# Two-layer graph network: the neighbour weight applied to each block in the normalisation stage, and output blocks finished inside the gather stage

### Which function is being tuned?

```python
# x (6250, 512); 100000 edges src -> dst, sorted by dst; all fp32
def L0(x, weight, bias, row=src, col=dst, edge_weight):
    support = x @ weight
    msgs = edge_weight[:, None] * support[col]
    return segment_sum(msgs, row, 6250) + bias

def L1(x, src, dst, W_self, W_neigh, b):
    agg = segment_sum(x[src], dst, 6250)
    deg = segment_sum(ones, dst, 6250)
    h_neigh = agg / maximum(deg, 1)[:, None]
    return relu(x @ W_self.T + h_neigh @ W_neigh.T + b)

x = layernorm(x + L0(x, ...))     # called x1 below
x = layernorm(x + L1(x, ...))
```

### Which lines change?

W_neigh is applied to a row of x1 before rows are summed, not to the sums. In the normalisation stage each normalised block is transposed and multiplied by W_neigh on TensorE, and the product z is stored to HBM beside x1; W_neigh is loaded when the products of layer 0 are done. The gather stage fetches rows of z in place of x1. There is no final stage: `end_of(b)` gives the group after which block b is taken to be complete, and the transposes, the W_self product, the division, the sum, the normalisation and the store of that block are placed between the groups around it. Blocks 47 and 48 end past the last group (`TAIL`) and are done after the loop, one after the other. The W_self product stays in PSUM until it is used, so it is no longer stored to HBM and loaded again. A flag, `any_late`, is computed from the destinations; were a group to add to a block after its planned end, another branch would be taken. The order of the gathers, the selection matrices and group sums are otherwise as before. Declarations, and some waits of removed code, are left out of the diff.

```diff
 EARLY = 6
 EVERY = 3
 ROOM = 4
+XIN = 3
+LAG = 2
...
         def sup_before(G):
             return min(BLOCKS, EARLY + (0 if G < 2 else (G - 2) // EVERY + 1))
+        def end_of(b):
+            G = 0
+            while G * G * BLOCKS < (b + 1) * GROUPS * GROUPS:
+                G += 1
+            return G + LAG
+        def ending(G):
+            return [b for b in range(BLOCKS) if end_of(b) == G]
+        TAIL = [b for b in range(BLOCKS) if end_of(b) >= GROUPS]
         def all_stored(eng, d, rings):
...
                 sp.wait_ge(sup_done, s - XT + 1)
                 sp.dma_start(xt_in_t[:, s % XT, :, :], xt[:, s, :, :]).then_inc(xt_in[s % XT], 16)
+            sp.wait_ge(sup_done, BLOCKS)
+            sp.dma_start(w_a[:], w_neigh.rearrange("(k p) n -> p k n", p=P)).then_inc(wn_in, 16)
             sp.wait_ge(flag_ready, 1)
             wide = general(sp)
...
                 for k in range(ACCS):
                     sp.dma_start(accs[:, q, k * D:(k + 1) * D], acc_tensors[k][i * P:(i + 1) * P, :]).then_inc(accs_in[q], 16)
                 if i == ROOM:
-                    sp.dma_start(w_a[:], w_neigh.rearrange("(k p) n -> p k n", p=P)).then_inc(wn_in, 16)
                     sp.dma_start(w_s, w_self.rearrange("(k p) n -> p k n", p=P)).then_inc(ws_in, 16)
             all_stored(sp, n0, ROOM)
-            for r in range(ROUNDS):
...
-                sp.dma_start(xin[:, 0, :], x1_dram[r * P:(r + 1) * P, :]).then_inc(own_x_in, 16)
...
-            for i in range(BLOCKS):
...
-                sp.dma_start(own_in[:, q, :], own_dram[i * P:(i + 1) * P, :]).then_inc(xin_ready[q], 16)
-                sp.dma_start(xin[:, q, :], x1_dram[i * P:(i + 1) * P, :]).then_inc(xin_ready[q], 16)
+            for b in range(BLOCKS):
+                if b >= XIN:
+                    sp.wait_ge(n1.y_ready, b - XIN + 1)
+                sp.dma_start(xin[:, b % XIN, :], x1_dram[b * P:(b + 1) * P, :]).then_inc(xin_ready[b % XIN], 16)
             all_stored(sp, n1, 2)
         @block.gpsimd
         def _(pool):
             nc.gpsimd.iota(col_i, pattern=[[1, P]], base=0, channel_multiplier=0).then_inc(iotas, 1)
             nc.gpsimd.iota(par_i[:], pattern=[[0, 1]], base=0, channel_multiplier=1).then_inc(iotas, 1)
+            nc.gpsimd.iota(group_i, pattern=[[1, GROUPS]], base=0, channel_multiplier=0).then_inc(iotas, 1)
             pool.wait_ge(flag_ready, 1)
...
                     alone(pool)
             nc.gpsimd.memset(agg[:], 0.0).then_inc(agg_zero, 1)
-            all_stored(pool, n0, ROOM)
-            with pool.If(wide == 0):
+            for q in range(2):
+                pool.wait_ge(z_stored[q], 16 * uses(q, 2, BLOCKS))
+            pool.wait_ge(late_ready, 1)
+            is_late = late(pool)
+            with pool.If(is_late == 0):
                 for k in range(CHUNKS):
                     G, c = k // GROUP, k % GROUP
                     if c == 0 and G >= RING:
...
                         alone(pool)
                     slot = G % RING * GROUP + c
                     nc.gpsimd.indirect_dma_start(
-                        gathered[:, slot, :], None, x1_dram,
+                        gathered[:, slot, :], None, z_dram,
                         bass.IndirectOffsetOnAxis(idx_all[:, k:k + 1].bitcast(U32), axis=0),
                     ).then_inc(rows_in[slot], 16)
...
                 act.wait_ge(d.normed, i + 1)
                 act.dma_start(to[i * P:(i + 1) * P, :], xo[:, q, :]).then_inc(d.stored[q], 16)
+            def x1_turn(i):
+                act.wait_ge(z_transposed, i + 1)
+                if i >= 2:
+                    act.wait_ge(z_projected, i - 1)
+                nc.scalar.activation(x1_t[:, i % 2, :, :], psum_z_t[i % 2][:].rearrange("p (k n) -> p k n", k=KT),
+                                     ACT.Copy).then_inc(z_t_ready, 1)
+            def z_store(i):
+                act.wait_ge(z_projected, i + 1)
+                if i >= 2:
+                    act.wait_ge(z_stored[i % 2], 16 * (i // 2))
+                nc.scalar.activation(z_out[:, i % 2, :], psum_y[i % 2][:], ACT.Copy).then_inc(z_ready, 1)
+                act.wait_ge(z_ready, i + 1)
+                act.dma_start(z_dram[i * P:(i + 1) * P, :], z_out[:, i % 2, :]).then_inc(z_stored[i % 2], 16)
             root(n0, 0, 0)
             for i in range(BLOCKS):
                 if i + 1 < BLOCKS:
                     root(n0, i + 1, (i + 1) % ROOM)
                 norm(n0, i, i % ROOM, ROOM, y0, xo0, x1_dram)
-            all_stored(act, n0, ROOM)
-            def own_turn(r):
...
-                nc.scalar.activation(x_t[:, 0, :, :], psum_xt[:].rearrange("p (k n) -> p k n", k=KT), ACT.Copy).then_inc(own_t_ready, 1)
-            def own_out(r):
...
-                nc.scalar.activation(xo1[:, 0, :], psum_y[0][:], ACT.Copy).then_inc(own_ready, 1)
...
-                act.dma_start(own_dram[r * P:(r + 1) * P, :], xo1[:, 0, :]).then_inc(own_stored, 16)
-            with act.If(wide == 0):
+                if i >= 1:
+                    x1_turn(i - 1)
+                if i >= 2:
+                    z_store(i - 2)
+            x1_turn(BLOCKS - 1)
+            z_store(BLOCKS - 2)
+            z_store(BLOCKS - 1)
+            for q in range(2):
+                act.wait_ge(z_stored[q], 16 * uses(q, 2, BLOCKS))
+            act.wait_ge(late_ready, 1)
+            is_late = late(act)
+            def own_turn(b):
+                act.wait_ge(own_transposed, b + 1)
+                if b >= 2:
+                    act.wait_ge(own_projected, b - 1)
+                nc.scalar.activation(x_t[:, b % 2, :, :], psum_xt[:].rearrange("p (k n) -> p k n", k=KT), ACT.Copy).then_inc(own_t_ready, 1)
+            def finish(b):
+                norm(n1, b, b % 2, 2, y1, xo1, out)
+            with act.If(is_late == 0):
                 def cut(G):
                     if G >= SEL:
...
                     nc.scalar.copy(sel_b[:, G % SEL, :, :], sel[:, G % SEL, :, :].bitcast(F32)).then_inc(counts_ready, 1)
                     if G + 1 < GROUPS:
                         cut(G + 1)
-                    if G % RING == 0 and G > 0:
-                        own_out(G // RING - 1)
-                    if G % RING == 1:
-                        own_turn(G // RING)
-                own_out(ROUNDS - 1)
+                    for b in ending(G + 2):
+                        if b not in TAIL:
+                            own_turn(b)
+                    for b in ending(G - 2):
+                        root(n1, b, b % 2)
+                    for b in ending(G - 4):
+                        finish(b)
+                for b in range(BLOCKS):
+                    if end_of(b) + 2 >= GROUPS and b not in TAIL:
+                        root(n1, b, b % 2)
+                    if end_of(b) + 4 >= GROUPS and b not in TAIL:
+                        finish(b)
+                for b in TAIL:
+                    own_turn(b)
+                    root(n1, b, b % 2)
+                    finish(b)
             with act.Else():
-                for r in range(ROUNDS):
-                    own_turn(r)
-                    own_out(r)
                 def place_group(G, first):
                     if not first:
...
                 place_group(0, True)
                 with act.Fori(1, GROUPS) as G:
                     place_group(G, False)
...
-            def stage(i):
...
-                nc.scalar.activation(staged[:, i % 2, :], agg[:, i, :], ACT.Copy, scale=rdeg[:, i:i + 1]).then_inc(staged_ready, 1)
-            def transposes_out(i):
...
-                nc.scalar.activation(agg_t[:, i % 2, :, :], psum_t[:].rearrange("p (k n) -> p k n", k=KT), ACT.Copy).then_inc(t_ready, 1)
...
-            stage(0)
-            stage(1)
-            transposes_out(0)
-            for i in range(BLOCKS):
-                if i + 1 < BLOCKS:
-                    transposes_out(i + 1)
-                if i + 2 < BLOCKS:
-                    stage(i + 2)
...
-                    root(n1, i - 1, (i - 1) % 2)
-                    norm(n1, i - 1, (i - 1) % 2, 2, y1, xo1, out)
...
             nc.vector.tensor_copy(any_wide[:], any_f[:]).then_inc(flag_ready, 1)
             dve.wait_ge(flag_ready, 1)
             wide = general(dve)
+            nc.vector.tensor_copy(blk_f, blk_i[:])
+            then(nc.vector.tensor_copy(due_f, group_i))
+            then(nc.vector.tensor_scalar(due_f, due_f, float(-1 - LAG), BLOCKS ** 0.5 / GROUPS, ALU.add, ALU.mult))
+            then(nc.vector.tensor_tensor(due_sq, due_f, due_f, ALU.mult))
+            then(nc.vector.tensor_tensor(due_sq, due_sq, blk_f, ALU.subtract))
+            then(nc.vector.tensor_scalar(due_sq, due_sq, 0.99, None, ALU.is_ge))
+            then(nc.vector.tensor_tensor(due_sq, due_sq, wide_f, ALU.max))
+            then(nc.vector.tensor_reduce(any_f[:], due_sq, AX.X, ALU.max))
+            nc.vector.tensor_copy(any_late[:], any_f[:]).then_inc(late_ready, 1)
             def match(G):
...
             scales(n0, BLOCKS - 1, (BLOCKS - 1) % ROOM)
```

(164 more changed lines are left out.)

54 lines of the change are left out of this document (8 added, 46 removed).

### Where does the old version spend its time?

One profiled execution on the slowest core, in us unless ns is written; L12 is line 12 of the kernel. 1 busy time (PEld: TensorE's weight loads), 2 busy tenths in 40 slices (PEclk: granted clock), 3 DMA queues, 4 the chain that ended last, 5 costly groups with the idle time before them and its releaser, 6 DMA issues.

```text
span 3132.6 us, 33934 instructions
## 1 busy us (share of the span) xinstructions
PE 2359.4 (75%) x8673; PEld 1193.5 (38%) x8673; DVE 1666.7 (53%) x5002; ACT 1166.6 (37%) x2011; POOL 2035.5 (65%) x1575
## 2 busy tenths in 40 slices
PE   0367888888888887777775005888988888888999
PEld 0134444444444444343332002444444444444444
DVE  2034555555555555555553785555555555555566
ACT  0024444444444444444443232222222222222455
POOL 0037778878878888888887204777777777777200
PEclk6688999999999999998898557999999999999999
DMA  9959999999999999999999997777777777777565
GB/s 320 389 105 133 143 147 145 144 146 150 148 144 148 141 139 138 140 142 137 140 137 138 384 374 225 232 232 230 228 228 230 226 225 228 230 230 232 178 203 190
DMA packets 281759, 612.28 MB, mean 195 GB/s; under 512 B 34161, under 2 KB 34290, under 8 KB 281558
## 3 DMA queue, kind: packets, MB, share of 16 engines
q0 software_dynamic: 175616, 411.14, 71.3%
q1 hardware_dynamic: 57558, 105.02, 9.8%
q10 hardware_dynamic: 48384, 93.86, 8.2%
HBM read 326.25 MB, written 296.49 MB: 199 GB/s over the span
## 4 chain that ended last, share of the span: by engine, by line
DMA 44%; POOL 20%; PE 13%; issue 10%; DVE 5%; ACT 1%; SPq 0%; POOLq 0%; DVEq 0%; ACTq 0%
DMA acc<-room 41%; POOL room L445 15%; PE bank L1026 5%; POOL acc L404 5%; PE bank L971 4%; DVE room L790 3%; DMA room<-x_dram,idx_all 2%; PE bank L965 2%; DVE stats L771 1%; PE bank L993 1%; PE bank L1017 1%; SPq L365 0%; DMA room<-acc 0%; ACT room L518 0%; ACT room L567 0%
## 5 line engine op out<-in xcount | busy, mean ns | idle before, releaser
L404 POOL DMA_INDIRECT acc<-room x784 | 1238.8, 1580 | 479.2 <-ACT room L518 235.0
L445 POOL DMA_INDIRECT room<-x_dram,idx_all x784 | 774.8, 988 | 402.7 <-issue 228.8
L917 PE MATMUL bank<-room 128*128 128x512 f32 x1568 | 835.1, 654 | 38.0 <-ACT room L518 37.1
L518 ACT ACTIVATE room<-bank 128x512 f32<-128x512 f32 x784 | 467.2, 596 | 791.1 <-DMA acc<-room 750.9
L971 PE MATMUL bank<-room,sel 128*128 128x512 f32 x1176 | 557.6, 610 | 1.1 <-DMA room<-x_dram,idx_all 0.8
L746 DVE SCALAR_TENSOR_TENSOR room<-agg,in_hi,room 128x512 f32<-128x512 f32 x196 | 147.7, 754 | 740.4 <-ACT room L506 736.2
L909 PE MATMUL bank<-room 128*128 128x128 f32 x1568 | 242.6, 303 | 273.5 <-issue 267.5
L917 PEld LDWEIGHTS bank<-room 128*128 128x128 f32 x1568 | 286.6, 207 | 277.2 <-issue 150.4
L584 ACT CAST high<-room 128x512 fp32r<-128x512 f32 x196 | 121.1, 618 | 689.2 <-DMA room<-x_dram,idx_all 656.9
L909 PEld LDWEIGHTS bank<-room 128*128 128x128 f32 x1568 | 214.2, 209 | 414.3 <-issue 414.1
L723 DVE TENSOR_SCALAR room<-bank,room 128x128 f32<-128x128 f32 x784 | 266.9, 403 | 117.4 <-PE bank L898 117.4
(11 more groups left out here) (101 smaller groups left out, 2441.0 us busy)
## 6 DMA issues: line engine op xcount, KB each, us to landing
room<-acc SPq DMA_DIRECT2D x196, 256.0 KB, 4.9
acc<-agg ACTq DMA_DIRECT2D x3, 12800.0 KB, 69.2
room<-x_dram SPq DMA_DIRECT2D x98, 256.0 KB, 3.0
acc<-in_x ACTq DMA_DIRECT2D x1, 12544.0 KB, 52.3
acc<-room POOLq DMA_INDIRECT x784, 5.8
x_dram<-room ACTq DMA_DIRECT2D x49, 256.0 KB, 5.2
room<-x_dram,idx_all POOLq DMA_INDIRECT x784, 3.8
own_dram<-room ACTq DMA_DIRECT2D x49, 256.0 KB, 3.9
```

Of the source, the lines that this page charges most:

```text
L404: nc.gpsimd.indirect_dma_start(acc_tensors[acc_of(k)], bass.IndirectOffsetOnAxis(to_all[:, k:k + 1].bitcast(U32), axis=0), msg[:, k % MSG, ...
L445: nc.gpsimd.indirect_dma_start(gathered[:, slot, :], None, x1_dram, bass.IndirectOffsetOnAxis(idx_all[:, k:k + 1].bitcast(U32), axis=0),). ...
L518: nc.scalar.activation(msg[:, k % MSG, :], psum_msg[k % GROUP][:], ACT.Copy).then_inc(msg_ready, 1)
L917: nc.tensor.matmul(psum_msg[c][:], mix[:, q, c * P:(c + 1) * P], win[:, q, :], start=True, stop=True).then_inc(msg_summed, 1)
```

### How long did it take before?

| | |
|---|---|
| median of three executions | 3135.45 us (3132.17 to 3142.81) |
| profiled execution: its own time | 3134.46 us |
| its span in the profile | 3132.6 us |
| granted TensorE clock, mean | 0.9 of full |
| TensorE busy | 2359.4 us (75%) |
| GpSimd busy | 2035.5 us (65%) |
| VectorE busy | 1666.7 us (53%) |
| ScalarE busy | 1166.6 us (37%) |
| first stage (messages), with setup | 0 to about 1738 us |
| normalisation stage | about 1738 to 1935 us |
| gather stage | about 1935 to 2936 us |
| final stage | about 2936 us to the end |

### What was expected?

The prediction took transfers to bound normalisation, GpSimd's 784 indirect gathers the gather stage, and TensorE the final stage. From 3135 us, +48 in normalisation, +35 in gathers and -169 at the end gave about 3050 us, range 3010 to 3100.

### Faster or slower?

Change in run time: -4.0%.

The changed kernel takes 3010.77 us (median of 4, 3009.21 to 3022.57) against 3138.22 us (median of 4) for the kernel before: a ratio of 0.9603, 95% interval 0.9573 to 0.9634, so about 4% faster. The prediction was 3050 us, 3010 to 3100.

The account below looks back on a forecast made before the run.

Parts of the forecast that it names:

- +48 us in the normalisation stage: Normalisation stage: storing z, the added transposes and products, and the last block's drain lengthen it by 48 us.
- +35 in the gather stage: Gather stage: finishing blocks between groups adds 35 us, mostly late.
- -169 at the end: After the last gather: the 197 us final stage goes, about 28 us of it stays, giving back 169 us.
- the two blocks that are left: Tail: two blocks run one after the other, with handoffs and a last store about 28 us.
- 4.0 us were forecast for the product with its transposes: Tail: products of a block take 4.0 us, ahead of VectorE's 2.6 us and ScalarE's 2.3 us.
- the allowance for handoffs: Tail: handoffs and a last store are included in the about 28 us for two blocks.
- held by transfers at 340 GB/s: Normalisation stage: transfers, 94% busy at 340 GB/s, set its time before the change.
- 38 us for storing z: Normalisation stage: 49 stores of z, 12.8 MB, cost 38 us at 340 GB/s.
- The step that TensorE's granted clock would rise from 0.54: Normalisation stage: the added transposes and products raise TensorE's granted clock from 0.54; no target value given.
- late endings lift TensorE to 5.5 us a group: Gather stage, last quarter: a block ending every two groups brings TensorE to about 5.5 us a group, over GpSimd's 5.1.
- VectorE's block work delays the next selection: Gather stage: 2.6 us of VectorE per block sits before the next group's select, where only about 1.2 us is idle.
- The strongest way to the other side: Gather stage: 49 endings each delay the next group 3.5 us, adding 170 us, about 3185 us in all; slower had 0.10.

### Why was the prediction right in direction and short in size?

The kernel went from 3138 to 3011 us, 127 us less; forecast were 85 less, 3050 us, as a sum of +48 us in the normalisation stage, +35 in the gather stage and -169 at the end. Both costs were put too high, and for reasons that did not hold, so the time came out at the lower edge of the forecast range.

**The main cause, forecast rightly.** Before, the 49 blocks were finished after the last gather, 211 us, paced by TensorE. Now only two blocks are left there and the end takes 40 us: 171 us gone against 169 forecast. The work has not gone: it runs under the gathers, which GpSimd's instruction stream paces, and TensorE and VectorE had room there. That this is the cause is shown by leaving it out: with W_neigh moved to the normalisation stage and the blocks still finished after the gathers the kernel took 3105 us, 29 less than before, since VectorE then held the final stage for 152 us. Finishing under the gathers is worth the other three quarters. One size was met partly by luck: the two blocks that are left took 29 us from the last group's sum to the end, forecast were 28. The eight passes of a block's product took 5.4 and 6.5 us there, at a granted clock of 0.71 over the tail, where 4.0 us were forecast for the product with its transposes; the allowance for handoffs covered the difference.

**The W_neigh product had to move for that.** With TensorE's work for it in the gather stage too, the gathers took 1134 us instead of 1027, GpSimd waited 111 us for TensorE, and the kernel took 3137 us, as long as before. That kernel still paid the 29 us of the normalisation stage; without them it would be about 3108 us, an estimate, and most of the gain would still be gone.

**Normalisation, forecast +48, measured +29: the limit was misread.** The prediction took the stage as held by transfers at 340 GB/s and charged 38 us for storing z. That rate was a mean over a stretch that ran 26 us into the gather stage, and a share of 94% of the DMA engines does not say who waits. In the middle of the stage the kernel before moved 382 GB/s while VectorE waited 4 us for loads in all: VectorE set the pace, 3.48 us a block. With the change TensorE sets it, about 3.9 us, at 405 GB/s. From the first block's statistics to the last one's it took 186.7 us instead of 171.5, so where 38 us were charged the loop grew by 15; and from there to the first gather 19 us instead of 6.5, since the last block's products and second store hang on behind. With the store of z cut to a sixteenth the stage was 1.6 us shorter, and its loop 4 us, so the bytes of the store cost little. Transfers were not far off all the same: with one VectorE addition less the kernel before gained only 9 us in this stage, and then waited for loads at 399 GB/s. The step that TensorE's granted clock would rise from 0.54 was right: in the middle of the stage it was 1.00 with TensorE busy throughout, against 0.50 with TensorE idle.

**Gather stage, forecast +35, measured +15: a size and a cause missed.** The forecast was that late endings lift TensorE to 5.5 us a group, over GpSimd's pace, and that VectorE's block work delays the next selection. TensorE did reach 241 of 250 us in the last quarter, but that was 5.1 us a group at a pace of 5.3, as 20 blocks are finished in the last 47 groups, fewer than one in two groups. VectorE did delay selections: ScalarE, which copies the selection matrix, waited 84 us for it instead of 34. None of this reached GpSimd, which never waited longer than the 0.3 us that lie between any two gathers. The 15 us are longer gathers: 784 of them were busy for 775 us before and 790 us after. Of gathers that start beside a VectorE instruction with two operands in SBUF many are over 1000 ns (88 of 121 beside the compare that makes the selection matrix), beside those with one operand in PSUM none (0 of 213 beside the group sums). Each of these long gathers ends 0.82 us after the VectorE instruction, whenever it started itself, so it looks held until VectorE is done. The cause was tried on the largest kind: with one operand of the compare in PSUM, 0 of 90 were long, the stage fell from 1027 to 1004 us and the kernel to 2994 us (ratio to the kernel before 0.9542, interval 0.9508 to 0.9575, against 0.9603, 0.9573 to 0.9634, with the change alone). The Trainium skill, page SBUF — State Buffer, section "Who interferes with whom", states that a VectorE instruction with two SBUF inputs contends with a GpSimd instruction that reads SBUF, and that one with at most one SBUF input, outside the two-port performance modes, does not; these counts agree, for GpSimd's indirect gathers, which read their indices from SBUF.

Why the change has more long gathers than before, 158 to 109, is shown in part. It is the endings and not the rows of z, since with z gathered and no endings there were 103. Of the 15.1 us, by the VectorE instruction that runs when the gather starts, 8.4 stand beside the compare, 4.2 beside the row subtraction (which splits a gathered row for TensorE) and 2.5 beside the second addition of an ending, the one 512-column instruction with two operands in SBUF that the change adds. The first two are as many as before, but more gathers start early in them: within the first 0.5 us of any instruction with two operands in SBUF 160 gathers started instead of 109, only 12 of them beside the added one. Why the endings shift them that way stays open.

**The strongest way to the other side**, that each of 49 endings delays the next group by its whole 3.5 us (+170 us), did not come: the stage grew by 15 us, 0.3 us an ending.

### What carries over to other kernels?

Where one engine's instruction stream paces a long stage and leaves the others partly idle, work from the stage behind it can be finished there nearly free, but only what fits where that work piles up; move what does not fit to a stage where that engine is idle. With the W_neigh product in the gather stage too, TensorE had 1035 us of work for a stage of 1027, and the stage grew by 106 us: the last quarter was full, while 68 of 284 us of the first stood idle. To say what bounds a stage, read who waits for whom in its middle, not the share of a busy resource over a stretch that overlaps its neighbours. Where GpSimd issues gathers back to back, look at the spread of their durations and at what VectorE runs beside the long ones: reading one operand from PSUM took 23 us off this gather stage and 17 us off the kernel by the medians.

### What did the runs show of the hardware?

- A gather instruction of GpSimd takes 942 to 947 ns as a rule (minimum and median) and with the change up to 1816 ns. Of the 158 over 1000 ns with the change, 157 start beside a VectorE instruction with two operands in SBUF and end 0.82 us after it; the lengthening of the stage is theirs.
- One core moved 405 GB/s over 100 us of the normalisation stage, loads and stores together (1 MB in and 0.5 MB out a block). In the kernel before VectorE waited 4 us for loads in this stage, with 382 GB/s in its middle; with one addition a block less it waited 27 us, with 399 GB/s.
- With W_neigh moved but the blocks finished after the gathers, TensorE had next to no work in the final stage, and its granted clock there was 0.53, nearly all of it at the lower level (1.2 GHz). In the tail of the change, where the products of single blocks are apart, it was 0.71, between the two levels, and the eight passes of the last block's product took 6.5 us against 3.6 us in the normalisation stage, at 1.00 (2.4 GHz).
